# Second expert stage of a two-layer attention and expert kernel: row gathers issued five tiles ahead in place of eight

## The edit

Five tiles' gathers are issued ahead of the loop in place of eight, and turn t of the loop issues the gathers of tile t + 5. The gathers of tile 3 wait until tile 0 has been turned, those of tile 4 until tile 1 has been turned. The ring stays at eight places, and its wait at t - 8 stays. The amount of data, the number of instructions on every engine and their order on all engines but GpSimd stay.

```diff
@@ -44,7 +44,7 @@
 RING = 4
 XRING = 8
-AHEAD = 8
+AHEAD = 5
@@ -754,6 +754,8 @@ def gather1(t)
                 if t >= XRING:
                     pool.wait_ge(f1["xt_mm"], t - XRING + 1)
+                elif t in (3, 4):
+                    pool.wait_ge(f1["xt_mm"], t - 2)
                 for half in range(SPAN[t]):
                     alone(pool)
                     pool.indirect_dma_start(x_ring(t, half), None, xm_d,
```

## What the kernel has to compute

```python
xt = x.reshape(bs * slen, dim)
scores = softmax(xt @ gate_w.T)
top_scores, sel = top_k(scores, 2)
order = argsort(sel.reshape(-1), stable=True)
token_idx, eid = order // 2, sel.reshape(-1)[order]
routed_in = xt[token_idx] * top_scores.reshape(-1)[order][:, None]
for e in range(8):
    m = (eid == e)[:, None]
    xe = where(m, routed_in, 0.0)
    h = silu(xe @ w1[e]) * (xe @ w3[e])      # 256 -> 256
    out_routed = out_routed + where(m, h @ w2[e], 0.0)
out = (silu(xt @ w1s[0]) * (xt @ w3s[0])) @ w2s[0]
out = out.at[token_idx].add(out_routed)
```

## The kernel as it stood

| | |
|---|---|
| time, median of 3 | 815.41 us (815.32 to 818.68) |
| the profiled execution | 820.89 us, span 819.2 us |
| granted TensorE clock, mean | 0.969 |
| busy share of the span | PE 90%, DVE 72%, ACT 60%, POOL 36% |
| gathers of the stage | 39, first at 664.3 us, last at 759.5 us |
| memory traffic | 139.02 MB, mean 170 GB/s |

### One profiled run, no edit

How to read it: one execution, slowest core, us unless ns; L and a number is a source line. 1 busy time by engine, 2 the same in 40 slices (tenths; PEclk the granted TensorE clock), 3 DMA queues, 4 the chain that set the end, 5 groups by cost and what they waited for, 6 DMA issues and landing times.

```text
span 819.2 us, 13940 instructions
## 1 busy us (share of the span) xinstructions
PE 739.9 (90%) x4954; PEld 651.8 (80%) x4954; DVE 590.3 (72%) x1038; ACT 487.4 (60%) x827; POOL 292.6 (36%) x293
## 2 busy tenths in 40 slices
PE   5898999986999999999999999997977998998884
PEld 5666776765899998999998999996765787897773
DVE  6766765575868868878777878685578767777647
ACT  2566667311667667767676867675264655776641
POOL 9456557302032222131231231221250046777440
PEclk9999999996999999999999999999989999999998
DMA  5000101114756757867758756762600367888738
GB/s 177 2 1 0 39 15 52 52 52 161 274 195 212 283 181 260 259 214 232 260 201 269 255 209 232 259 196 88 212 0 1 112 211 228 253 266 249 228 101 296
DMA packets 56374, 139.02 MB, mean 170 GB/s; under 512 B 6897, under 2 KB 25458, under 8 KB 56306
## 3 DMA queue, kind: packets, MB, share of 16 engines
q1 hardware_dynamic: 48818, 117.67, 42.8%
q0 software_dynamic: 7488, 20.46, 7.7%
HBM read 117.39 MB, written 20.71 MB: 169 GB/s over the span
## 4 chain that ended last, share of the span: by engine, by line
PE 59%; DVE 16%; DMA 7%; ACT 5%; POOL 5%; issue 4%; SPq 1%; POOLq 0%; DVEq 0%; ACTq 0%
PE ps L334 54%; DVE w_lo L1187 7%; DMA wr<-in_w1gu 6%; ACT w_hi L785 3%; POOL p_lo L690 2%; PE ps L2217 1%; DVE h_lo L1187 1%; PE ps L2173 1%; DVE x_a L1204 1%; DMA xnb<-y_d 1%; DVE x_all L1835 1%; POOL x_all L733 1%; POOL x_all L732 1%; SPq L567 1%; SPq L563 1%
## 5 line engine op out<-in xcount | busy, mean ns | idle before, releaser
L1187 DVE TENSOR_TENSOR w_lo<-wr,w_hi 128x1024 fp32r<-128x1024 f32 (+2 forms) x193 | 221.5, 1161 | 55.7 <-ACT w_hi L785 55.0
L785 ACT ACTIVATE w_hi<-wr 128x1024 fp32r<-128x1024 f32 (+2 forms) x193 | 192.0, 1000 | 35.3 <-DMA wr<-in_w1gu 18.4
L334 PE MATMUL ps<-xe_hi,w_hi 128*128 128x256 f32 x600 | 172.1, 287 | 4.7 <-issue 1.6
L334 PE MATMUL ps<-xe_hi,w_lo 128*128 128x256 f32 x600 | 169.8, 283 | 0.0
L334 PE MATMUL ps<-xe_lo,w_hi 128*128 128x256 f32 x600 | 169.7, 283 | 0.0
L709 POOL DMA_INDIRECT y_d<-ye,sca x39 | 43.4, 1114 | 276.7 <-ACT ye L940 272.2
L334 PE MATMUL ps<-w_hi,h_hi 128*128 128x256 f32 x422 | 124.3, 294 | 10.7 <-DVE h_lo L1187 7.9
L334 PEld LDWEIGHTS ps<-xe_hi,w_hi 128*128 128x128 f32 x600 | 114.9, 192 | 8.3 <-issue 4.2
L334 PE MATMUL ps<-w_lo,h_hi 128*128 128x256 f32 x422 | 119.2, 282 | 0.0
L334 PE MATMUL ps<-w_hi,h_lo 128*128 128x256 f32 x422 | 119.1, 282 | 0.0
L334 PEld LDWEIGHTS ps<-xe_lo,w_hi 128*128 128x128 f32 x600 | 115.0, 192 | 0.0
(11 more groups left out here) (340 smaller groups left out, 1507.0 us busy)
## 6 DMA issues: line engine op xcount, KB each, us to landing
wr<-in_w SPq DMA_DIRECT2D x144, 512.0 KB, 4.4
wr<-in_w1gu SPq DMA_DIRECT2D x24, 512.0 KB, 4.8
wr<-in_w1d SPq DMA_DIRECT2D x24, 256.0 KB, 3.2
xn_d<-xnb SPq DMA_DIRECT2D x8, 512.0 KB, 3.5
wr<-y_d SPq DMA_DIRECT2D x8, 512.0 KB, 7.5
x_all<-in_x SPq DMA_DIRECT2D x4, 512.0 KB, 5.8
xm_d<-xnb SPq DMA_DIRECT2D x4, 512.0 KB, 3.0
xnb<-y_d SPq DMA_DIRECT2D x4, 512.0 KB, 5.8
```

The lines of the kernel that those rows point to most:

```text
L334: return nc.tensor.matmul(out, w, x, start=start, stop=stop, skip_group_check=True)
L785: return s.activation(o, i, ACT.Copy)
L1187: return v.tensor_tensor(o, a, b, ALU.subtract)
```

## Timing with the edit

New time over old: 1.0043, so close to no change.

The change makes the kernel slower: the median goes from 818.13 us to 821.25 us (42 runs of each, taken together), ratio 1.0043, 95% interval 1.0028 to 1.0057. That is small, but the whole interval lies above 1. With more runs the kernel before itself has a higher median than the 815.41 us of the first three.

A forecast was written before the change was run, and what follows sets the result against it. The prediction took the second expert stage's chain to run mostly through the 512 KB weight loads. Start -1, middle +1.5 and end +0.5 summed to +1 us, 816.4 us, range 812.8 to 819.6.

The forecast's parts named there:

- The start gains about 1 us, since most of the collision stays.: Start of the second expert stage: the weight load meeting the initial gathers shortens, at most 3.8 us, likelier 1 us.
- A gather that would come 0.8 to 1.4 us late in the middle.: Turn 12's second gather, now tile 17's, lands at 750.6 us; rows were split at 749.84 us; 1.4 us with the turning.
- Once the tiles behind have slipped by that much, the lateness is gone, so it is paid once, 1.5 us.: Middle turns: after the tiles behind slip by the lateness, none remains, so the loss is paid about once, 1.5 us.
- The landing time.: Middle turns: a gather lands 4.2 us after its start, so the one at 746.42 us lands at 750.6 us.
- Gathers meet the weight loads of later turns, 0.5 us.: End of the stage: gathers meet weight loads of turns 16 to 18, one already 6.54 us; estimated loss 0.5 us.

## Review

### Why the prediction was wrong

The prediction was 816.4 us, 1.0 us above the median it was given, with a range to 819.6 us; the measured median is 821.25 us, and the loss by the ratio 0.43%, 3.5 us. The direction was right and the size a third. The main cause of the loss is that TensorE, with the gathers issued five tiles ahead, waits for them to land: seven times and 10.7 us in all, against once and 0.4 us before. With six tiles ahead the waits are 0.4 us and the ratio 1.0000 (0.9981 to 1.0018); with the short lead put in alone, under the old start, TensorE waits 11.8 us and the ratio is 1.0081 (1.0056 to 1.0105).

Not all of the 10.7 us is lost, for TensorE had waits in these turns before, and the gathers' largely take their place. Who waited for whom in the turns before and, below it, after (us in total, times, longest; hf and h_lo are VectorE's products and their low parts, which TensorE needs for the down product):

```profile
PE ps L2434 <- DVE hf L1795: 7.3, 7, 1.5
PE ps L334 <- DVE h_lo L1187: 3.0, 5, 0.9
PE ps L334 <- issue: 1.6, 1, 1.6
PE ps L334 <- DVE x_all L1720: 1.2, 1, 1.2
```
```profile
PE ps L2412 <- DMA xnb<-xm_d,gat: 10.3, 6, 3.4
PE ps L2436 <- DVE hf L1797: 2.5, 4, 1.1
PE ps L334 <- DVE h_lo L1189: 1.6, 2, 0.9
PE ps L334 <- DVE x_all L1722: 1.1, 1, 1.1
```

The sums are 13.1 us before and 15.5 us after, 2.4 us more; a lower clock for a few microseconds (below) adds to that.

- *The start gains about 1 us, since most of the collision stays.* Not contradicted, but not shown. The long weight load went from 8.29 us to 7.80 us, and from the stage's first gather to the copy of tile 0's outputs it is 22.0 us in place of 22.6 us. But the kernel with the old start and the short lead behind it takes 21.6 us for the same stretch, so the difference is no larger than that between two executions with the same start. With the changed start alone the kernel took 1.0006 and, in another comparison, 1.0025 times the time before.
- *A gather that would come 0.8 to 1.4 us late in the middle.* The mechanism was right, and so was the place: tile 17's turning did wait, 1.62 us. But the prediction looked at this one tile, and spoke of the gathers of "the last eight turns" as pushed back, while those of every tile from 9 on come three turns later. The same sum for tile 12: the one gather of turn 7 started at 721.78 us before; the second one that tile 12 needs comes some 1.3 us later and lands 4.2 us after that, by this estimate at 727.3 us, where the rows were split at 726.43 us. So tile 12 was due to be late too, and it waited longest, 3.43 us.
- *Once the tiles behind have slipped by that much, the lateness is gone, so it is paid once, 1.5 us.* This is the step that failed. It leaves GpSimd's times as they are while TensorE slips, and gives the later gathers the slip as lead. They don't get it. First, the gathers of turn t stand in GpSimd's program behind the scatters of tile t - 1, which wait for that tile's outputs. After the wait of 3.43 us GpSimd stood idle ahead of the scatters of tiles 9 and 11, 1.08 and 1.15 us in place of its usual 0.30 us, together 1.6 us over, and the gathers of tile 17 started at 745.33 and 746.62 us, where the same places of the queue lay at 745.09 and 746.42 us before; TensorE waited again. Second, where GpSimd isn't held up it doesn't catch up: from 745.33 us on it issued eleven gathers and scatters one behind the other, 1.5 us each, before the last gather of tile 20 started at 761.98 us; that landed at 766.73 us, and the rows were turned at 766.78 us, after a wait of 3.25 us. The lead, from the start of a tile's last gather to the split of its rows, stays at 5.0, 5.7, 4.8 and 5.5 us for tiles 9, 12, 17 and 20 (17.3 to 20.2 us before), and every slower landing or issue is paid anew: 1.41, 3.43, 1.62 and 3.25 us. No run tells how much each of the two adds; scatters issued from another queue, which would part them, were not tried.
- *The landing time.* The median used, 4.2 us, was right (4.4 us after, up to 7.5 us). By the Trainium skill ("DMA: Bandwidth & Descriptors", section "Anatomy of one DMA — SWDGE (gpsimd) path") a DMA issued by GpSimd takes 2.0 us plus its bytes at 436 GB/s, which for the 128 KB of one gather is an estimate of 2.3 us. The trace comes near it only where the DMA engines are less busy: the shortest landing, 2.7 us, is at the stage's start, with a DMA share of 0.37. From 700 to 760 us, with a share of 0.81, it does not agree: 3.8 us is the shortest and 4.4 us the median. With 2.3 us the gather that starts at 746.42 us would land at 748.7 us, and one would have called the five tiles safe.
- *The clock,* of which the prediction had no term. Around and after the wait of 3.25 us TensorE's granted clock is 0.76 from 765 to 770 us and 0.90 from 770 to 775 us, where the kernel before has 1.00 in both, so part of the time went at the lower of its two levels (1.2 and 2.4 GHz): 5 x 0.24 + 5 x 0.10 = 1.7 us of clock. Twelve matmuls of 256 columns in the chain then take 2.37 us, against 1.44 us behind an earlier wait, 0.9 us more, and the work on TensorE behind them some 0.6 us more. So in this execution the clock is up to half of the 3.1 us by which the turns grew. The Trainium skill ("TensorE: Matmul & The Clock Gate", Part 1) has it that "the default state is throttled, and activity releases the throttle"; the trace agrees so far as the clock fell about a wait and came back while TensorE worked. Not every wait does it: after the 3.43 us at 728 us the granted clock stayed at 1.00. Nor is it peculiar to the change: the kernel with six tiles ahead shows 0.83 and 0.82 from 760 to 770 us, where TensorE had waited 1.8 us for VectorE. But over the unprofiled runs it goes with the gathers' waits: the median of the mean granted clock is 0.967 for the kernel before in both comparisons with the other kernels, 0.966 with six tiles ahead, and 0.962, 0.957 and 0.953 with five ahead and no added waits, the short lead under the old start, and four ahead (for the changed start with eight ahead it is 0.964 and 0.967).
- *Gathers meet the weight loads of later turns, 0.5 us.* Not shown: with six tiles ahead most of them are still moved, and the ratio is 1.0000.
- *The range.* It was put around a median of three runs of the kernel before, 815.41 us; over 42 runs that median is 818.13 us. This accounts for 2.7 us of the 4.9 us by which the time was missed. The rest is the loss itself: +1.0 us predicted, 3.1 us between the medians. Put around 818.13 us, the range would have held the measured time, and the step above would have been wrong all the same.

GpSimd's timeline after (start, us, engine, line, op, idle before) shows the two late scatters and the gathers of tile 17, which wait in the queue behind them:

```profile
733.28 1.43 POOL L770 DMA_INDIRECT y_d<-ye,sca  x1 [1.08 <-ACT ye L787]
...
742.32 1.42 POOL L770 DMA_INDIRECT y_d<-xr,sca  x1 [1.15 <-ACT xr L787]
744.04 0.99 POOL L770 DMA_INDIRECT y_d<-xr,sca  x1 [0.30 <-issue]
745.33 0.99 POOL L761 DMA_INDIRECT xnb<-xm_d,gat  x1 [0.30 <-issue]
746.62 1.11 POOL L761 DMA_INDIRECT xnb<-xm_d,gat  x1 [0.30 <-issue]
```

The busy time by stretch of the kernel before and, below it, of the kernel after (stretch, its length, PE, PEld, DVE, ACT, POOL, then granted clock, DMA share, GB/s) shows the wait and the clock behind it:

```profile
760.00:765.00 5.00, 3.95 (x26) 3.20 (x25) 4.65 (x8) 3.63 (x7) 2.74 (x3) 1.00 0.66 218
765.00:770.00 5.00, 4.08 (x34) 3.87 (x33) 1.50 (x3) 2.17 (x4) 1.27 (x2) 1.00 0.82 288
770.00:775.00 5.00, 4.36 (x37) 4.39 (x38) 4.38 (x7) 4.27 (x9) 2.99 (x3) 1.00 0.51 112
```
```profile
760.00:765.00 5.00, 3.48 (x22) 2.87 (x22) 4.25 (x6) 4.01 (x8) 4.09 (x4) 1.00 0.75 226
765.00:770.00 5.00, 3.22 (x19) 3.23 (x19) 1.91 (x4) 0.90 (x3) 4.08 (x4) 0.76 0.86 283
770.00:775.00 5.00, 5.00 (x41) 5.00 (x40) 3.10 (x5) 3.34 (x7) 2.78 (x4) 0.90 0.44 151
```

From 765 to 770 us TensorE completes 19 matmul records where it had 34 before, while GpSimd is busy 4.08 us in place of 1.27 us: it is still working off its queue.

### What to carry to other kernels

A lead in tiles is worth its time in turns less what the issuing queue and the landing take. Here one turn is about 4.5 us. Five tiles of lead were a little too few (ratio 1.0043), six were enough (1.0000) and four far too few (1.0342): the cost isn't proportional to the tiles taken away, it has an edge. When a prefetch is issued from the queue that also sends off the results, it forms a loop with the consumer; a deficit in such a loop can come back each round, so don't count it once, and ask whether the queue has any time in a turn to catch up. Look at every tile's lead, not at one. To thin out a busy start without a short lead in the turns, take the lead down there and bring it back in the next turns; here that won nothing that the times show.

### What the runs showed of the hardware

- A gather of 128 KB took 2.7 to 7.8 us from issue to landing in all these kernels, median 3.9 to 4.7 us. A lead has to cover the upper part: with 7.0 to 10.8 us of lead at tiles 9, 12 and 17 TensorE waited 0.4 us, with 4.8 to 5.7 us it waited 10.7 us.
- Indirect DMAs cost GpSimd about 1.3 us each: 0.94 to 0.99 us at best, 1.4 to 2.0 us now and then, and 0.3 us between them. With 3.25 of them for a tile on average (39 gathers and 39 scatters for 24 tiles) that is at least 4.2 us of a turn of 4.5 us. From 700 to 760 us of the kernel before GpSimd is busy for 46.5 us, and all but about 1 us of the rest are these pauses. It is busy for only 36% of the whole span, and yet in these turns it has almost no slack with which to catch up.
- Waits that recur cost more than themselves where the granted clock falls with them: with four tiles ahead TensorE waited 25.8 us for gathers, the mean granted clock over the turns was 0.91 against 1.00, and the kernel lost 28 us, although before the change TensorE also stood idle for some 13 us of these turns. A single wait need not do it: after one of 3.43 us the clock stayed at 1.00, about one of 3.25 us it fell.
